# A recurrent network's TensorE program, written as loops over its steps

## The chip, the cores and the metric

The kernel runs on all 8 cores of one Trainium2 chip. Each core works alone on an eighth of the batch, with all the weights. The metric is the device time in microseconds of the slowest core.

## The reference

Two recurrences run one after the other over 64 time steps, on 64 rows of 512 values. The first is a GRU; its output is added to its input. The second is an ODE step of fourth order whose drive is that sum; it has four stages, each with a tanh and a 512 x 512 product:

```
gi = x @ W_ih + b_ih;  gh = h @ W_hh + b_hh          # GRU, step t
r = sigmoid(i_r + h_r);  z = sigmoid(i_z + h_z);  n = tanh(i_n + r * h_n)
h = (1 - z) * n + z * h;   drive = x + h
dq = q - q**3 / 3 - p + drive + tanh(q) @ coupling.T + bias   # 4 times a step, at 4 stages
dp = 0.08 * (q + 0.7 - 0.8 * p)
q, p = clip(q + 0.01 / 6 * (dq1 + 2 * dq2 + 2 * dq3 + dq4)), clip(p + ...)
out[t] = drive + q
```

Stage s + 1 needs the q of stage s, and a step needs the q and h of the step before, so nothing can run ahead except the input projection gi.

## The kernel before

**Layout.** A core has 8 rows of the batch. The 512 values lie on 128 partitions in K = 4 blocks, so that h or q is a tile of 128 x 32. A product of a 512 x 512 matrix is 4 x 4 blocks of 128 x 128 weights. For accuracy every float32 operand is split into two float16 parts, hi and lo. A product takes 16 matmuls with the lo weights (32 columns) and 16 with the hi weights (40 columns, both parts of the vector), each with its own weight load: 32 pairs of a load and a matmul.

**A step on TensorE.** The program is written out for all 64 steps. Step t runs `coupling(t, 0)`, `gate_r`, `coupling(t, 1)`, `gate_n`, `coupling(t, 2)`, `gate_z`, `coupling(t, 3)` (L412 to L421), seven products of 32 pairs. The gates belong to the GRU of step t + 1 and fill the time in which the other engines turn the sums of a stage into the next tanh. The input projection of 16 later steps is cut into 12 pieces of 8 matmuls (`project`, L371); one piece follows the fourth coupling in 12 of every 16 steps, 36 times in all (`piece_of`, L223). The first 16 steps are projected ahead of the loop.

**The other engines.** ScalarE takes the tanh of q in two halves (`tanh`, L463) and h's hi part (`hidden_hi`, L451). VectorE makes hi and lo parts of the tanh, in the order hi of half 0, hi of half 1, lo of half 0, lo of half 1 (L645, L649), the lo part of h (`hidden_lo`, L589), the sums of the gates, and the new q out of the coupling's sums (`stage_end`, L683). GpSimd adds what is not urgent. SyncE loads everything in the first 35 us and stores four steps at a time.

**Order.** Each engine's program is written by hand. Engines wait on semaphores that count up and never down, one for each product of an operation, against a value that grows with the step (`i + 1` in L321, `u + 1` in L338). TensorE also waits on sums of VectorE that free the accumulators it is about to overwrite: `z_sum_ready` (L349), `n_hidden_ready` (L353), `r_sum_ready` (L357), and the second half's q of the stage before, `q_ready[1]` (L324). A wait is carried by the next instruction where that has room; where two waits meet, as ahead of each gate, one becomes an instruction of its own in the engine's sequencer (L338 in the profile).

Of the kernel before, what the change touches and what calls it, by code (L numbers as in the profile page):

```python
# [5 lines left out]
P = 128  # L6
# [56 lines left out]
CHUNK = 16  # L63


def gru_rk4_kernel(nc, x_in, cond_in, wih_in, whh_in, cpl_in, bih_in, bhh_in, bias_in, out):
# [21 lines left out]
    with ExitStack() as ctx:  # L88
# [75 lines left out]

        gi_summed, gi_part_ready, gi_ready = sem("gi_summed"), sem("gi_part_ready"), sem("gi_ready")

        h_hi_ready, h_lo_ready, h_ready = sem("h_hi_ready"), sem("h_lo_ready"), sem("h_ready")
        r_done, z_done, n_done = sem("r_done"), sem("z_done"), sem("n_done")
        r_low_ready, r_sum_ready, r_ready = sem("r_low_ready"), sem("r_sum_ready"), sem("r_ready")
        z_low_ready, z_sum_ready, z_ready = sem("z_low_ready"), sem("z_sum_ready"), sem("z_ready")  # L170
        n_low_ready, n_hidden_ready, n_reset_ready, n_sum_ready = sem("n_low_ready"), sem("n_hidden_ready"), sem("n_reset_ready"), sem("n_sum_ready")
        n_ready, h_minus_n_ready, z_part_ready = sem("n_ready"), sem("h_minus_n_ready"), sem("z_part_ready")

        th_hi_ready, th_ready, th_lo_ready, rk_done = pair("th_hi_ready"), pair("th_ready"), pair("th_lo_ready"), pair("rk_done")
        q_ready, q_loaded = pair("q_ready"), sem("q_loaded")
        given_ready = [None] + [sem(f"given{s}_ready") for s in (1, 2, 3)]
        sq_ready, part_ready, rest_ready = sem("sq_ready"), sem("part_ready"), sem("rest_ready")
# [114 lines left out]
        @block.tensor  # L292
        def _(pe):
            def products(ps, i, w, w_cols, v16, k, first=False, last=False):

                weights, is_hi = w
                start = 0 if is_hi else B
                return nc.tensor.matmul(ps[:, i * W16:(i + 1) * W16 - start], weights[:, k, w_cols:w_cols + P],  # L298
                                        v16[:, k, start:W16], start=first, stop=last, skip_group_check=True)

            def coupling_blocks(w, ks, out_half, first=False, last=False):


                weights, is_hi = w
                groups = slice(0, 5) if is_hi else slice(1, 5)
                moving = slice(0, W16) if is_hi else slice(0, 4 * B)
                mm = None
                for i in range(HALF_K):
                    for k in ks:
                        m = out_half * HALF_K + i  # L310
                        mm = nc.tensor.matmul(th_sums(out_half)[:, groups, i * B:(i + 1) * B], weights[:, k, m * P:(m + 1) * P],  # L311
                                              th16[:, k, moving].rearrange("p (g b) -> p g b", b=B),
                                              start=first and i == 0 and k == ks[0],
                                              stop=last and i == HALF_K - 1 and k == ks[-1], skip_group_check=True)
                return mm

            def coupling(t, s):
                i = 4 * t + s
                half0, half1 = range(HALF_K), range(HALF_K, K)
                hi, lo = (cpl_hi, True), (cpl_lo, False)  # L320
                pe.wait_ge(th_hi_ready[0], i + 1)  # L321
                coupling_blocks(lo, half0, 0, first=True)
                if i > 0:
                    pe.wait_ge(q_ready[1], i)  # L324
                coupling_blocks(lo, half0, 1, first=True)
                pe.wait_ge(th_hi_ready[1], i + 1)
                coupling_blocks(lo, half1, 0)
                coupling_blocks(lo, half1, 1)
                pe.wait_ge(th_lo_ready[0], i + 1)
                coupling_blocks(hi, half0, 0)  # L330
                pe.wait_ge(th_lo_ready[1], i + 1)
                coupling_blocks(hi, half1, 0, last=True).then_inc(rk_done[0], 1)
                coupling_blocks(hi, half0, 1)
                coupling_blocks(hi, half1, 1, last=True).then_inc(rk_done[1], 1)

            def gate(u, gate_cols, ps, done):

                pe.wait_ge(h_hi_ready, u + 1)  # L338
                for m in range(K):
                    for k in range(K):  # L340
                        products(ps, m, (whh_lo, False), gate_cols + m * P, h16, k, m == 0 and k == 0)
                pe.wait_ge(h_lo_ready, u + 1)
                for m in range(K):
                    for k in range(K):
                        mm = products(ps, m, (whh_hi, True), gate_cols + m * P, h16, k, last=m == K - 1 and k == K - 1)
                mm.then_inc(done, 1)

            def gate_r(u):
                pe.wait_ge(z_sum_ready, u)  # L349
                gate(u, 0, ps_rz, r_done)  # L350

            def gate_n(u):
                pe.wait_ge(n_hidden_ready, u)  # L353
                gate(u, 2 * GATE, ps_n, n_done)

            def gate_z(u):
                pe.wait_ge(r_sum_ready, u + 1)  # L357
                gate(u, GATE, ps_rz, z_done)

            def project_block(g, k, start):  # L360

                c, m = piece(g)
                steps = slice(c * CHUNK, (c + 1) * CHUNK)
                at = gi_cols(g, 0)
                both = gi_bank(g)[:, 2 * CB * (g % 2 if g < M3 else 0):][:, 0:2 * CB].rearrange("p (c n) -> p c n", c=2)
                nc.tensor.matmul(both, wih_hi[:, k, m * P:(m + 1) * P], x16[:, k, :, steps, :].rearrange("p c t b -> p c (t b)"),  # L366
                                 start=start, stop=False, skip_group_check=True)
                return nc.tensor.matmul(at, wih_lo[:, k, m * P:(m + 1) * P], x16[:, k, 1, steps, :].rearrange("p t b -> p (t b)"),
                                        start=False, stop=k == K - 1, skip_group_check=True)

            def project(g):  # L371

                pe.wait_ge(gi_ready, g)
                if piece(g)[1] == 0:
                    pe.wait_ge(x_lo_ready, 2 * K * (piece(g)[0] + 1))
                for k in range(K):
                    mm = project_block(g, k, k == 0)
                mm.then_inc(gi_summed, 1)


            pe.wait_ge(x_lo_ready, 2 * K)
            for k in range(K):
                for m in range(M3):
                    if m % (M3 // 2) == 0:
                        pe.wait_ge(wih_lo_ready, 2 * k + m // (M3 // 2) + 1)
                    mm = project_block(m, k, k == 0 and m % 2 == 0)
                    if k == K - 1:
                        mm.then_inc(gi_summed, 1)


            def first_gate(k, gate_cols, ps, done):
                for m in range(K):
                    products(ps, m, (whh_lo, False), gate_cols + m * P, h16, k, k == 0 and m == 0)
                    mm = products(ps, m, (whh_hi, True), gate_cols + m * P, h16, k, last=k == K - 1 and m == K - 1)
                if k == K - 1:
                    mm.then_inc(done, 1)

            pe.wait_ge(h_lo_ready, 1)
            pe.wait_ge(gi_ready, 6)
            for k in range(K):  # L400
                pe.wait_ge(whh_lo_ready, 2 * k + 1)
                first_gate(k, 0, ps_rz, r_done)
                pe.wait_ge(whh_lo_ready, 2 * k + 2)
                first_gate(k, 2 * GATE, ps_n, n_done)
                first_gate(k, GATE, ps_gi, z_done)
            pe.wait_ge(cpl_lo_ready, K)
            pe.wait_ge(gi_ready, M3)
            for t in range(T):


                u = t + 1
                coupling(t, 0)  # L412
                if u < T:
                    gate_r(u)
                coupling(t, 1)
                if u < T:
                    gate_n(u)
                coupling(t, 2)
                if u < T:
                    gate_z(u)  # L420
                coupling(t, 3)  # L421
                for g in piece_of(t):
                    project(g)

        @block.scalar
        def _(act):
# [23 lines left out]

            def hidden_hi(u):  # L451
                act.wait_ge(h_ready, u) if u else act.wait_ge(cond_loaded, 16)
                nc.scalar.activation(h16[:, :, HI], by_block(h[:, :]), ACT.Copy, scale=H_SCALE).then_inc(h_hi_ready, 1)

            def gate_tanh(u, dst, src, src_ready, done, scale):
                act.wait_ge(src_ready, u + 1)
# [95 lines left out]
        def _(dve):  # L552
# [34 lines left out]
                   ALU.add, gi_ready)  # L587

            def hidden_lo(u):  # L589
                dve.wait_ge(h_hi_ready, u + 1)  # L590
                fma(h16[:, :, LO], by_block(h[:, :]), H_SCALE, h16[:, :, HI], h_lo_ready, ALU.subtract)

            def gate_low(u, summed, ps, low_part, low_done, add, join=GATE_JOIN):

# [48 lines left out]
            def tanh_hi(t, s, a):  # L643
                dve.wait_ge(th_ready[a], 4 * t + s + 1)
                nc.vector.tensor_scalar(th16[:, blocks(a), TH_HI], by_block(ps_th[a][:, 0:HB]), TH_SCALE[s], None,  # L645
                                        op0=ALU.mult).then_inc(th_hi_ready[a], 1)

            def tanh_lo(t, s, a):
                dve.wait_ge(th_hi_ready[a], 4 * t + s + 1)  # L649
                fma(th16[:, blocks(a), TH_LO], by_block(ps_th[a][:, 0:HB]), TH_SCALE[s], th16[:, blocks(a), TH_HI], th_lo_ready[a],  # L650
                    ALU.subtract)

            def clip_q(t):
# [316 lines left out]
```

## Time and profile before

| | |
|---|---|
| median of 3 runs | 469.38 us (466.97 to 470.88) |
| profiled execution | 469.08 us; span of its slowest core 467.3 us |
| spans of the 8 cores | 463.2 to 467.3 us |
| TensorE: matmuls, weight loads | 14,720 and 14,720; busy 90% and 86% of the span |
| VectorE, ScalarE, GpSimd | busy 89%, 63%, 62% |
| start-up until the first clip of q (L656) | 41.1 us on the slowest core |

The span is the time from the first to the last instruction of a core. A busy matmul row overlaps with its neighbours, since matmuls are pipelined; the row of the weight loads (PEld) shows the pace at which pairs are issued. "Issue" as the releaser of an idle stretch means that the profile shows nothing that the engine waited for. Names ending in q (PEldq, SPq) are the sequencers, which run ahead of their engines.

### The profile page before, as it was taken

To read this page: it belongs to the slowest core of one execution; us is meant where nothing else is said; L and a number is where in the kernel's file an instruction comes from. 1 tells how busy PE (TensorE), PEld (TensorE's weight loads), DVE (VectorE), ACT (ScalarE), POOL (GpSimd) and SP (SyncE) were. 2 spreads that over 40 slices of the span, in tenths; PEclk is the share of its full clock that TensorE was granted. 3 is DMA by queue.
4 is the path that set the end of the run, shared out by engine and by line. 5 is a ranking of instruction groups with operands and counts; after the bars stand their busy time and mean duration, and the time that the engine had idled before them with its cause. 6 is when DMAs were issued, how large, how long until landed. Compare 5 with 4: busy or idle time off the path is not lost.

```text
span 467.3 us, 36855 instructions; the slowest of 8 cores (463.2 to 467.3 us)
## 1 busy us (share of the span) xinstructions
PE 418.8 (90%) x14720; PEld 401.4 (86%) x14720; DVE 415.4 (89%) x3274; ACT 295.1 (63%) x1759; POOL 289.9 (62%) x1220
## 2 busy tenths in 40 slices
PE   1649899999998899999998899999999889888985
PEld 1539899999998899999998899899999888888984
DVE  3799998999899998998899998899999998899986
ACT  4776666666666666666666666666666665656663
POOL 0117766766676666666666666666676667666763
PEclk9957888888888889999999999999999999899997
DMA  8960000000000000000000000000000000000000
GB/s 202 301 221 6 5 11 6 11 4 6 13 5 11 5 11 6 5 12 6 11 6 11 4 11 6 5 11 7 11 6 10 7 5 11 6 10 7 11 5 9
DMA packets 6508, 11.83 MB, mean 25 GB/s; under 512 B 1216, under 2 KB 3264, under 8 KB 6336
## 3 DMA queue, kind: packets, MB, share of 16 engines
q1 hardware_dynamic: 6336, 9.47, 7.0%
q8 instruction: 116, 1.90, 1.7%
q14 instruction: 56, 0.46, 0.4%
HBM read 8.42 MB, written 1.05 MB: 20 GB/s over the span
## 4 chain that ended last, share of the span: by engine, by line
PE 56%; DVE 19%; POOL 8%; issue 6%; ACT 4%; SPq 3%; DMA 3%; DVEq 0%; POOLq 0%
PE ps_chain L311 32%; PE ps_rz L298 14%; PE ps_n L298 7%; DVE th L645 3%; DMA cpl_raw<-cpl_in 3%; PE ps_gi L366 2%; DVE q L689 2%; POOL y L846 2%; POOL given_base L843 2%; DVE th L555 2%; DVE z_part L559 2%; ACT z_tanh L457 1%; SPq L281 1%; DVE ps_chain L555 1%; POOL q_step_e L843 1%
## 5 line engine op out<-in xcount | busy, mean ns | idle before, releaser
L311 PE MATMUL ps_chain<-th,cpl_lo 128*128 128x32 f16 x4096 | 147.2, 177 | 25.4 <-DVE th L645 19.0
L311 PEld LDWEIGHTS ps_chain<-th,cpl_lo 128*128 128x128 f16 x4096 | 122.7, 96 | 37.3 <-DVE th L645 29.4
L311 PE MATMUL ps_chain<-th,cpl_hi 128*128 128x40 f16 x4096 | 143.9, 180 | 0.9 <-issue 0.7
L311 PEld LDWEIGHTS ps_chain<-th,cpl_hi 128*128 128x128 f16 x4096 | 121.8, 96 | 1.4 <-issue 1.2
L466 ACT ACTIVATE ps_th<-q 128x16 f32<-128x16 f32 x384 | 61.4, 180 | 65.7 <-DVE q L689 63.3
L645 DVE TENSOR_SCALAR th<-ps_th 128x16 f16<-128x16 f32 x512 | 81.2, 174 | 6.3 <-ACT ps_th L466 5.0
L689 DVE TENSOR_REDUCE q<-ps_chain 128x16 f32<-128x48 f32 x384 | 68.9, 205 | 15.0 <-PE ps_chain L311 11.7
L298 PE MATMUL ps_rz<-h,whh_lo 128*128 128x32 f16 x2032 | 72.2, 177 | 7.2 <-DVE gi L562 4.8
L298 PE MATMUL ps_rz<-h,whh_hi 128*128 128x40 f16 x2032 | 72.5, 180 | 1.3 <-issue 1.0
L555 DVE SCALAR_TENSOR_TENSOR th<-ps_th,th 128x16 f16<-128x16 f32 x512 | 71.2, 171 | 0.0
L298 PEld LDWEIGHTS ps_rz<-h,whh_lo 128*128 128x128 f16 x2032 | 61.1, 96 | 8.1 <-issue 6.4
L298 PEld LDWEIGHTS ps_rz<-h,whh_hi 128*128 128x128 f16 x2032 | 61.1, 96 | 1.9 <-issue 1.7
L846 POOL TENSOR_TENSOR y<-q,b 128x32 f32<-128x32 f32 x64 | 18.7, 293 | 67.5 <-DVE q L656 67.5
L843 POOL TENSOR_TENSOR b_sum<-b_sum,b_term 128x32 f32<-128x32 f32 x126 | 32.3, 256 | 28.6 <-ACT b_term L478 23.6
L478 ACT ACTIVATE y_kappa<-y 128x32 f32<-128x32 f32 x128 | 29.0, 226 | 26.6 <-POOL y L846 24.2
L470 ACT ACTIVATE sq<-q 128x32 f32<-128x32 f32 x192 | 40.9, 213 | 0.0
L555 DVE SCALAR_TENSOR_TENSOR ps_chain<-part,given 128x32 f32<-128x32 f32 x192 | 39.0, 203 | 0.1
L559 DVE SCALAR_TENSOR_TENSOR part<-sq,q 128x32 f32<-128x32 f32 x192 | 37.9, 198 | 0.0
L298 PE MATMUL ps_n<-h,whh_lo 128*128 128x32 f16 x1024 | 36.6, 177 | 1.3 <-DVE whh_lo L555 1.3
L689 DVE TENSOR_REDUCE q_raw<-ps_chain 128x16 f32<-128x48 f32 x128 | 26.2, 205 | 11.9 <-PE ps_chain L311 6.4
L298 PE MATMUL ps_n<-h,whh_hi 128*128 128x40 f16 x1024 | 36.6, 180 | 0.0
L846 POOL TENSOR_TENSOR y<-q,b_next 128x32 f32<-128x32 f32 x128 | 32.2, 252 | 2.4 <-DVE q L689 2.0
(95 smaller groups left out, 941.3 us busy)
## 6 DMA issues: line engine op xcount, KB each, us to landing
wih_raw<-wih_in SPq DMA_DIRECT2D x8, 384.0 KB, 9.9
whh_raw<-whh_in SPq DMA_DIRECT2D x8, 384.0 KB, 11.8
x<-x_in SPq DMA_DIRECT2D x4, 256.0 KB, 12.8
cpl_raw<-cpl_in SPq DMA_DIRECT2D x4, 256.0 KB, 13.6
out<-x SPq DMA_DIRECT2D x16, 64.0 KB, 1.6
h<-cond_in SPq DMA_DIRECT2D x1, 16.0 KB, 10.2
bih<-bih_in SPq DMA_DIRECT2D x1, 6.0 KB, 9.1
bhh<-bhh_in SPq DMA_DIRECT2D x1, 6.0 KB, 8.8
```

What stands on the lines that cost most here:

```text
L298: return nc.tensor.matmul(ps[:, i * W16:(i + 1) * W16 - start], weights[:, k, w_cols:w_cols + P], v16[:, k, start:W16], start=first, stop= ...
L311: mm = nc.tensor.matmul(th_sums(out_half)[:, groups, i * B:(i + 1) * B], weights[:, k, m * P:(m + 1) * P], th16[:, k, moving].rearrange("p ...
L366: nc.tensor.matmul(both, wih_hi[:, k, m * P:(m + 1) * P], x16[:, k, :, steps, :].rearrange("p c t b -> p c (t b)"), start=start, stop=Fals ...
L466: nc.scalar.activation(ps_th[a][:, 0:HB], stage_input(s)[:, cols(a)], ACT.Tanh, scale=1 / UNIT).then_inc(th_ready[a], 1)
L470: nc.scalar.activation(sq[:, :], stage_input(s), ACT.Square, scale=1 / UNIT).then_inc(sq_ready, 1)
L478: nc.scalar.activation(dst, src, ACT.Copy, scale=factor).then_inc(done, 1)
L555: nc.vector.scalar_tensor_tensor(out=dst, in0=a, scalar=c, in1=add, op0=ALU.mult, op1=op1).then_inc(done, 1)
L559: nc.vector.scalar_tensor_tensor(out=dst, in0=a, scalar=c, in1=factor, op0=ALU.add, op1=ALU.mult).then_inc(done, 1)
L645: nc.vector.tensor_scalar(th16[:, blocks(a), TH_HI], by_block(ps_th[a][:, 0:HB]), TH_SCALE[s], None, op0=ALU.mult).then_inc(th_hi_ready[a], 1)
L689: nc.vector.tensor_reduce(dst, to_sum(a), axis=mybir.AxisListType.X, op=ALU.add).then_inc(q_ready[a], 1)
L843: nc.gpsimd.tensor_tensor(dst, a, b_, ALU.add).then_inc(done, 1)
L846: nc.gpsimd.tensor_tensor(dst, a, b_, ALU.subtract).then_inc(done, 1)
```

## The change

TensorE's program becomes a sequence of loops whose body is one step: for each of the three chunks projected inside, a loop of the steps without a projection (3 or 4 of them) and a loop of the 12 steps with one; then a loop of the last 16 steps with gates; then four couplings. That is seven copies of the body in place of 63. Inside a loop a wait can't grow with the step, so the parts of tanh and of h are counted on one semaphore each (`th_parts`, `h_parts`), and TensorE takes the counts back with an instruction of its own: 4 in each coupling, 2 in the first gate. The waits on VectorE's sums, on `gi_ready` and on `x_lo_ready` in the projection are left out. The projection takes its weight columns from the loop's counter, `bass.ds(m * P, P)`. The other engines' work and its order stay; their increments and one wait of VectorE (`tanh_lo`) go to the new semaphores.

```diff
-            def coupling(t, s):
-                i = 4 * t + s
+            def coupling():
                 half0, half1 = range(HALF_K), range(HALF_K, K)
                 hi, lo = (cpl_hi, True), (cpl_lo, False)
-                pe.wait_ge(th_hi_ready[0], i + 1)
+                pe.wait_ge(th_parts, 1)
                 coupling_blocks(lo, half0, 0, first=True)
-                if i > 0:
-                    pe.wait_ge(q_ready[1], i)
                 coupling_blocks(lo, half0, 1, first=True)
-                pe.wait_ge(th_hi_ready[1], i + 1)
+                pe.wait_ge(th_parts, 2)
                 coupling_blocks(lo, half1, 0)
                 coupling_blocks(lo, half1, 1)
-                pe.wait_ge(th_lo_ready[0], i + 1)
+                pe.wait_ge(th_parts, 3)
                 coupling_blocks(hi, half0, 0)
-                pe.wait_ge(th_lo_ready[1], i + 1)
+                pe.wait_ge(th_parts, 4)
+                pe.sem_inc(th_parts, -4)
                 coupling_blocks(hi, half1, 0, last=True).then_inc(rk_done[0], 1)
...
-            def gate(u, gate_cols, ps, done):
-                pe.wait_ge(h_hi_ready, u + 1)
+            def gate(gate_cols, ps, done, first=False):
+                if first:
+                    pe.wait_ge(h_parts, 1)
...
-                pe.wait_ge(h_lo_ready, u + 1)
+                if first:
+                    pe.wait_ge(h_parts, 2)
+                    pe.sem_inc(h_parts, -2)
...
-            def gate_r(u):
-                pe.wait_ge(z_sum_ready, u)
-                gate(u, 0, ps_rz, r_done)
-            def gate_n(u):
-                pe.wait_ge(n_hidden_ready, u)
-                gate(u, 2 * GATE, ps_n, n_done)
-            def gate_z(u):
-                pe.wait_ge(r_sum_ready, u + 1)
-                gate(u, GATE, ps_rz, z_done)
...
-            def project(g):
-                pe.wait_ge(gi_ready, g)
-                if piece(g)[1] == 0:
-                    pe.wait_ge(x_lo_ready, 2 * K * (piece(g)[0] + 1))
+            def project(c, m):
+                steps = slice(c * CHUNK, (c + 1) * CHUNK)
+                both = ps_gi[:, 0:2 * CB].rearrange("p (c n) -> p c n", c=2)
                 for k in range(K):
-                    mm = project_block(g, k, k == 0)
+                    nc.tensor.matmul(both, wih_hi[:, k, bass.ds(m * P, P)], x16[:, k, :, steps, :].rearrange("p c t b -> p c (t b)"),
+                                     start=k == 0, stop=False, skip_group_check=True)
+                    mm = nc.tensor.matmul(ps_gi[:, 0:CB], wih_lo[:, k, bass.ds(m * P, P)],
+                                          x16[:, k, 1, steps, :].rearrange("p t b -> p (t b)"),
+                                          start=False, stop=k == K - 1, skip_group_check=True)
                 mm.then_inc(gi_summed, 1)
...
-            for t in range(T):
-                u = t + 1
-                coupling(t, 0)
...
+            def step():
+                coupling()
+                gate(0, ps_rz, r_done, first=True)
+                coupling()
+                gate(2 * GATE, ps_n, n_done)
+                coupling()
+                gate(GATE, ps_rz, z_done)
+                coupling()
+            at = 0
+            for c in range(1, CHUNKS):
+                first_piece = next(t for t in range(T) if piece_of(t) == [c * M3])
+                with nc.tensor.Fori(at, first_piece):
+                    step()
+                with nc.tensor.Fori(0, M3) as m:
+                    step()
+                    project(c, m)
+                at = first_piece + M3
+            with nc.tensor.Fori(at, T - 1):
+                step()
+            for _ in range(4):
+                coupling()
...
             def tanh_hi(t, s, a):
                 dve.wait_ge(th_ready[a], 4 * t + s + 1)
                 nc.vector.tensor_scalar(th16[:, blocks(a), TH_HI], by_block(ps_th[a][:, 0:HB]), TH_SCALE[s], None,
-                                        op0=ALU.mult).then_inc(th_hi_ready[a], 1)
+                                        op0=ALU.mult).then_inc(th_parts, 1)
             def tanh_lo(t, s, a):
-                dve.wait_ge(th_hi_ready[a], 4 * t + s + 1)
-                fma(th16[:, blocks(a), TH_LO], by_block(ps_th[a][:, 0:HB]), TH_SCALE[s], th16[:, blocks(a), TH_HI], th_lo_ready[a],
+                dve.wait_ge(th_parts, a + 1)
+                fma(th16[:, blocks(a), TH_LO], by_block(ps_th[a][:, 0:HB]), TH_SCALE[s], th16[:, blocks(a), TH_HI], th_parts,
                     ALU.subtract)
```

## Rows read from the trace of the kernel before

**Rows 1.** Busy time of two engines, share of the span, instructions (page, part 1).
```profile
PE 418.8 (90%) x14720; PEld 401.4 (86%) x14720; DVE 415.4 (89%) x3274; ACT 295.1 (63%) x1759; POOL 289.9 (62%) x1220
```

**Rows 2.** Chain of waits by engine (page, part 4), shares of the span.
```profile
PE 56%; DVE 19%; POOL 8%; issue 6%; ACT 4%; SPq 3%; DMA 3%; DVEq 0%; POOLq 0%
```

**Rows 3.** The clip of q, cores 4, 5, 7: times min/median/max, first and last start.
```profile
L656 DVE TENSOR_SCALAR q<-q_raw x64: 169/170/181, 42.5 to 460.4; 128x32 f32<-128x32 f32 x64
...
L656 DVE TENSOR_SCALAR q<-q_raw x64: 170/172/181, 41.1 to 464.5; 128x32 f32<-128x32 f32 x64
...
L656 DVE TENSOR_SCALAR q<-q_raw x64: 170/172/181, 43.1 to 463.5; 128x32 f32<-128x32 f32 x64
```

**Rows 4.** Waits of the loads, core 5: waiter <- releaser: total us, times, longest.
```profile
PEld ps_rz L298 <- issue: 8.2, 11, 5.0
PEld ps_chain L311 <- issue: 3.5, 10, 0.5
```

**Rows 5.** The same on core 4.
```profile
PEld ps_rz L298 <- issue: 5.7, 4, 4.9
...
PEld ps_chain L311 <- issue: 0.5, 3, 0.2
PEld ps_gi L368 <- issue: 0.3, 1, 0.3
PEld ps_n L298 <- issue: 0.2, 1, 0.2
```

**Rows 6.** Order of time, core 5, a gate: start us, us, engine, what, idle before.
```profile
112.22 0.25 PEld L298 LDWEIGHTS ps_rz<-h,whh_lo 128*128 128x128 f16 x7 [0.37 <-issue]
```

**Rows 7.** Windows: stretch, us, busy us (count) by engine, granted clock, DMA.
```profile
287.78:295.64 7.87, 7.36 (x255) 6.96 (x254) 6.80 (x56) 4.82 (x30) 5.05 (x22) 1.00 0.02 4
```

**Rows 8.** DMA queues of instructions, PE's and the others' (page, part 3): packets, MB, share.
```profile
q8 instruction: 116, 1.90, 1.7%
q14 instruction: 56, 0.46, 0.4%
```

**Rows 9.** PE's separate waits: all of core 5, one of its, one of core 0.
```profile
L338 PEldq EVENT_SEMAPHORE  x189: 51/51/51, 34.7 to 455.1; - x189
...
L338 PEldq EVENT_SEMAPHORE  x1: 51/51/51, 202.3 to 202.3; - x1
...
L338 PEldq EVENT_SEMAPHORE  x1: 51/51/51, 439.5 to 439.5; - x1
```

**Rows 10.** Order of time, core 5, the end of a step without projection.
```profile
376.36 0.29 DVE L555 SCALAR_TENSOR_TENSOR th<-ps_th,th 128x16 f16<-128x16 f32 x2
...
376.69 0.47 PEld L311 LDWEIGHTS ps_chain<-th,cpl_hi 128*128 128x128 f16 x16
...
377.93 0.50 PEld L311 LDWEIGHTS ps_chain<-th,cpl_lo 128*128 128x128 f16 x16 [0.77 <-DVE th L645]
```

**Rows 11.** Order of time, core 5, from a projection into the next step.
```profile
200.96 0.10 PEld L366 LDWEIGHTS ps_gi<-x,wih_hi 128*128 128x128 f16 x1
...
201.47 0.10 PEld L368 LDWEIGHTS ps_gi<-x,wih_lo 128*128 128x128 f16 x1
201.56 0.17 DVE L645 TENSOR_SCALAR th<-ps_th 128x16 f16<-128x16 f32 x1
...
201.78 0.50 PEld L311 LDWEIGHTS ps_chain<-th,cpl_lo 128*128 128x128 f16 x16 [0.21 <-DVE th L645]
...
201.96 0.25 DVE L555 SCALAR_TENSOR_TENSOR th<-ps_th,th 128x16 f16<-128x16 f32 x2
...
202.21 0.47 PEld L311 LDWEIGHTS ps_chain<-th,cpl_hi 128*128 128x128 f16 x16
```

**Rows 12.** Order of time, core 0, loads where nothing was queued ahead.
```profile
439.47 0.10 PEld L311 LDWEIGHTS ps_chain<-th,cpl_hi 128*128 128x128 f16 x1 [0.39 <-issue]
439.56 0.43 PEld L298 LDWEIGHTS ps_rz<-h,whh_lo 128*128 128x128 f16 x14
```

**Rows 13.** Bytes moved by core 5's DMA, 112.0 to 114.8 us in 40 slots.
```profile
GB/s 0 0 0 0 0 0 0 0 0 0 0 0 0 0 0 0 0 0 234 0 0 0 0 0 0 0 0 0 0 0 0 117 0 0 0 0 0 0 0 0
```

More of the change, by code:

```diff
@@ L165, in gru_rk4_kernel @@
         gi_summed, gi_part_ready, gi_ready = sem("gi_summed"), sem("gi_part_ready"), sem("gi_ready")
-        h_hi_ready, h_lo_ready, h_ready = sem("h_hi_ready"), sem("h_lo_ready"), sem("h_ready")
+        h_parts, h_ready = sem("h_parts"), sem("h_ready")
         r_done, z_done, n_done = sem("r_done"), sem("z_done"), sem("n_done")
@@ L172, in gru_rk4_kernel @@
         n_ready, h_minus_n_ready, z_part_ready = sem("n_ready"), sem("h_minus_n_ready"), sem("z_part_ready")
-        th_hi_ready, th_ready, th_lo_ready, rk_done = pair("th_hi_ready"), pair("th_ready"), pair("th_lo_ready"), pair("rk_done")
+        th_parts, th_ready, rk_done = sem("th_parts"), pair("th_ready"), pair("rk_done")
         q_ready, q_loaded = pair("q_ready"), sem("q_loaded")
@@ L396, in first_gate @@
                     mm.then_inc(done, 1)
-            pe.wait_ge(h_lo_ready, 1)
+            pe.wait_ge(h_parts, 2)
+            pe.sem_inc(h_parts, -2)
             pe.wait_ge(gi_ready, 6)
@@ L407, in _ @@
             pe.wait_ge(gi_ready, M3)
-            for t in range(T):
-                u = t + 1
-                coupling(t, 0)
[L413 to L423, printed above, removed]
+            def step():
[19 more added lines that the diff above has]
+                coupling()
         @block.scalar
@@ L452, in hidden_hi @@
                 act.wait_ge(h_ready, u) if u else act.wait_ge(cond_loaded, 16)
-                nc.scalar.activation(h16[:, :, HI], by_block(h[:, :]), ACT.Copy, scale=H_SCALE).then_inc(h_hi_ready, 1)
+                nc.scalar.activation(h16[:, :, HI], by_block(h[:, :]), ACT.Copy, scale=H_SCALE).then_inc(h_parts, 1)
             def gate_tanh(u, dst, src, src_ready, done, scale):
@@ L589, in hidden_lo @@
             def hidden_lo(u):
-                dve.wait_ge(h_hi_ready, u + 1)
-                fma(h16[:, :, LO], by_block(h[:, :]), H_SCALE, h16[:, :, HI], h_lo_ready, ALU.subtract)
+                dve.wait_ge(h_parts, 1)
+                fma(h16[:, :, LO], by_block(h[:, :]), H_SCALE, h16[:, :, HI], h_parts, ALU.subtract)
             def gate_low(u, summed, ps, low_part, low_done, add, join=GATE_JOIN):
```

## The prediction

> **What bounds the kernel now.** I read the busy shares first. PE is busy for 90% of the span and DVE for 89% [rows 1], so neither has room, and the chain of waits puts 56% of the span on PE and 19% on DVE [rows 2]. Then the steps. The clip of q runs once a step (64 times), so its first and last start give the length of 63 steps: on core 4 from 42.5 to 460.4, 417.9 us; on core 5, the slowest, from 41.1 to 464.5, 423.4 us; on core 7 420.4 us [rows 3]. All cores do the same work, so the 5.5 us between cores 4 and 5 are a disturbance and not work. The waits of the weight loads say which: loads whose idle ends in "issue" (nothing to wait for) add up, without the one long case of the start-up in the row of ps_rz, to 3.5 + 8.2 - 5.0 = 6.7 us on core 5 [rows 4] and to 0.5 + 5.7 - 4.9 + 0.3 + 0.2 = 1.8 us on core 4 [rows 5]. A look at one: the loads of a gate are cut at 112.22, seven of its 16 come after 0.37 us of nothing [rows 6]. Between two such cuts, at 287.78 and 295.64, lie 254 loads and 255 matmuls [rows 7], some 512 instructions, so the cuts fall on a grid. The grid is that of the instruction fetch: queue q8 moved 116 packets, 1.90 MB, so 16.4 KB or 256 instructions of 64 bytes each [rows 8], and 116 x 256 = 29,700 is PE's program (14,720 loads, as many matmuls, 189 separate waits [rows 9] and little else). So PE stops at some of its crossings from one 256-instruction block to the next, where the instructions queued ahead of it run out before the sequencer is done with the crossing. After the start-up there are about 112 crossings; the stops differ from core to core.
>
> **What the fetch costs in time.** Between cores 4 and 5, 4.9 us more of "issue" idle go with 5.5 us more of steps: 1.12 us for one. At that slope core 4's 1.8 us are worth 2.0 us, and the steps without any stop would take 417.9 - 2.0 = 415.9 us. DVE's 89% is in that number: it is what is left when PE never starves.
>
> **The change part by part.**
> Loops. The body of a step is 7 x 64 loads and matmuls, 5 counts taken back and two loop instructions, some 455 slots, 1.8 blocks. Seven copies, the three with a projection a little longer, and the last four couplings, are about 3,430 slots: 13 crossings into new code in place of 112. If a body stays in the instruction memory while it repeats, 13/112 of the present mean loss remains. I take the mean loss as that between cores 4 and 5, (2.0 + 7.5)/2 = 4.7 us, which leaves 0.6 us. Steps: 415.9 + 0.6 = 416.5 us. Over the start-up nothing changes: its code stays straight. The slowest core is then the one that starts its steps last: core 7, at 43.1, and with core 5's 467.3 - 464.5 = 2.8 us behind the last clip [rows 3] the span is 43.1 + 416.5 + 2.8 = 462.4 us. The profiled execution took 469.08 us at a span of 467.3, 1.8 us around it; so 464.2 us before costs.
>
> Back edges, plain steps. An addition and a branch sit behind the fourth coupling. There PE idles 0.77 us for the next tanh [rows 10], so they cost nothing in 27 of the 63 steps (without the cover, some 0.1 to 0.2 us each).
>
> Back edges and register addresses, projection steps. In 36 steps the eight loads of the projection get their address from a register, and the branch follows. On the engine the projection runs from 200.96 to its last load at 201.47 and the next coupling starts at 201.78, after 0.21 us of waiting for DVE [rows 11]: 0.82 us from the first load to the next coupling's. The sequencer is ahead by the 12 pairs behind the last wait, 0.3 us, so it has about 1.1 us for eight addresses, eight loads, an addition and a branch. No row shows a register instruction or a taken branch. Nearest are the sequencer's own semaphore instructions, 51 ns each [rows 9], and one that ran with nothing queued ahead: on core 0, between a load at 439.47 and the next at 439.56, where 0.025 us is the pace (15 loads to the next in 0.47 - 0.10 us, [rows 11]) [rows 9, 12]. Bounds: nothing, if they fit in 1.1 us; upward 0.09 us for each of 16 plus 0.14 us for the loop's end, 1.58 - 1.1 = 0.5 us a step, 17 us. Nearest is 51 ns for an address and as much for its load: 0.82 + 0.14 = 0.96 us, which fits. I take nothing and keep the 17 us for rival A.
>
> Counts taken back. Each coupling gets a semaphore instruction that waits for the fourth part and subtracts 4. Until now the wait stood on a load and lay in the engine's queue; now the sequencer stands there, and what is queued behind it is 12 pairs and everything after. It is tightest in the first coupling of a step: DVE's two low parts end at 202.21, a semaphore is seen 0.05 us later (the high part ends at 201.73, the load starts at 201.78), the semaphore instruction adds 0.09 us, so the load could start at 202.35; it is due as the fifth of those from 202.21 on, at 202.31 [rows 11]. That is 0.04 us late, 63 x 0.04 = 2.5 us if all of it counts, and nothing if the next tanh, for which PE waits anyway, absorbs it. A fourth coupling has more room: low parts done at 376.65, fifth load at 376.79 [rows 10], 0.14 us where 0.05 + 0.09 are needed, and I take the second and third to be like it. I take 0.3 us, since PE waits for DVE once more in the next two couplings, and keep 0 and 2.5.
> The one count of h parts per step stands behind 16 pairs that were free to run: nothing, and 0.07 x 63 = 4 us if its cover were gone.
>
> Dropped waits. 189 semaphore instructions of 51 ns go, but they ran ahead of the engine: that of the first gate at 202.3, when the 12 last pairs of the coupling (0.3 us) were still to start [rows 9, 11]: nothing; without that cover they would be worth 189 x 0.07 = 13 us, which these rows exclude. The waits on DVE's sums had all been met before the parts of h or tanh that PE also waits for: nothing. DVE's own instructions and their order do not change. SP's, POOL's and DMA queues carry nothing new; some 100 fetches of 1.1 us are gone from engines that idle after 35 us: nothing.
>
> Sum: 464.2 + 0.3 = **464.5 us**, 4.6 us under the profiled 469.08, which is 0.3 under the median of 469.38.
>
> **A rule that speaks against the loops.** What the trace shows is one fetch per block and none repeated [rows 8], because nothing jumps. The Trainium skill (Runtime: NRT & Kernel Launch, Instruction fetch mechanics) says that fetch ahead is purely sequential and that a taken branch to code outside the two blocks held stalls for a fetch. A body of 1.8 blocks would by that rule miss on every back edge. The same skill (Advanced Engine Details and Errata, ISA Cache) gives TensorE 128 KB, four times the other engines; by that the body would stay. No run so far shows either. By the first the sum would be the time of rival B, by the second it is the 464.5 above.
>
> **The rivals.**
> A. The sequencer cannot keep up in the projection (slower). Place: the eight register-addressed loads, then the branch. It decides once an address and its load take over (1.1 - 0.14)/8 = 0.12 us. At 0.14 (51 ns and 0.09) the step is 0.16 us longer, 6 us; at 0.18, 17 us: 470 to 482 us, take 475. For it: PE has only 0.21 us to spare there, and 0.09 us is seen where nothing is queued. Against: 51 ns for most of such instructions. Chance 0.15.
> B. Every back edge fetches (much slower). A fetch packet takes 1.7% x 16 x 467.3 / 116 = 1.10 us [rows 8], and it starts in the 19th slot of 0.07 us from 112.0, 1.04 us after the crossing at 112.22 [rows 13]: 2.1 us for a miss. Of 56 back edges 23 are plain, with 0.77 + 0.3 us of cover, and 33 follow a projection, with 0.21 + 0.3: 23 x 1.0 + 33 x 1.6 = 76 us, 541 us. For it: nothing in the trace says how many blocks are held. Against: PE's blocks are twice the size of the other engines' (0.46 MB in 56 packets is 8.2 KB [rows 8]), so more is kept for PE. Chance 0.07.
> C. The loops do not remove the stops, because the sequencer loses the time at any crossing and not by fetching. Then 1.8 crossings a step go on as before: 469.1 plus the 0.3 us of cost, about 469.4 us. For it: the stop at 112.22 ends 1.04 us before the fetch even starts [rows 6, 13]. Against: preparing that fetch is itself what a crossing would do, and a block held needs none. Chance 0.08.
> Forecast 0.70, between 461.5 (no costs, an early start of the steps) and 470.
>
> **How the numbers follow.** A measurement of this kernel can tell about 1% from no change, 464.7 to 474.1 us. Of the forecast's 0.70, whose value is just under the lower bound, 0.44 lies under it and 0.26 (costs of 0.2 us or more above those taken) within. A gives 0.06 within and 0.09 slower, C 0.08 within, B 0.07 slower. Faster 0.44, same 0.40, slower 0.16. The range 461.5 to 474 leaves out B, the upper half of A, and some 0.04 below.
>
> **What would show it.** Right: q8 at 25 to 35 packets; "issue" idle of the loads after 41 us under 1 us on every core; the steps' length within 1.5 us between all cores, near 417 us; in projection steps still some idle before the first coupling, released by DVE. Counts too dear: the fifth cpl_hi load of the first coupling late by 0.04 us and the steps 2.5 us longer in sum. A: idle of "issue" between the last ps_gi load and the next coupling in 36 steps and not in the others. B: over 56 more q8 packets. C: few q8 packets, yet cuts of 0.2 to 0.6 us once or twice a step. I am wrong altogether if the steps without any stop are longer than 415.9 us for a cause that I have not named.

## The result and the profile after

Over 38 runs of each on one chip the changed kernel takes 470.45 us (469.24 to 471.97) and the kernel before 469.03 us (466.97 to 470.88). The ratio is 1.0036, 95% interval 1.0026 to 1.0045: a little slower, within the 1% that I had called no change. I had forecast 464.5 us, a gain of 1%. The time lies inside the range of 461.5 to 474, but the sign is wrong: the interval lies wholly above 1.

The page of the changed kernel's slowest core, busy times and PE's queue of instructions:

```profile
span 468.7 us, 37440 instructions; the slowest of 8 cores (467.0 to 468.7 us)
PE 413.8 (88%) x14720; PEld 398.4 (85%) x14720; DVE 415.4 (89%) x3274; ACT 298.9 (64%) x1759; POOL 290.9 (62%) x1220
...
q8 instruction: 15, 0.25, 0.2%
```

The fetches fell from 116 [rows 8] to 15. The cores now lie within 1.7 us of each other, where they were 4.1 us apart. The weight loads' waits (waiter, releaser, total us, times, longest) show what became of the stops:

```profile
PEld ps_chain L313 <- DVE th L651: 30.9, 54, 0.8
...
PEld ps_chain L313 <- issue: 3.0, 1, 3.0
...
PEld ps_rz L300 <- issue: 0.3, 1, 0.3
```

Both cases of "issue" lie in the first 41 us, the start-up. After it this core has none, where core 5 had 6.7 us before [rows 4], and the other cores have 0.2 us at most. So the stops at the crossings are gone, as forecast, and the kernel is still no faster. The clip of q says where the time went. Its rows (times min/median/max, first and last start) for the whole, for 12 steps with a projection, and for 12 steps without one:

```profile
L662 DVE TENSOR_SCALAR q<-q_raw x64: 170/172/183, 44.0 to 465.9; 128x32 f32<-128x32 f32 x64
...
L662 DVE TENSOR_SCALAR q<-q_raw x13: 170/172/173, 165.2 to 247.1; 128x32 f32<-128x32 f32 x13
...
L662 DVE TENSOR_SCALAR q<-q_raw x13: 170/172/173, 355.5 to 433.8; 128x32 f32<-128x32 f32 x13
```

The 63 steps take 421.9 us, not my 416.5, and on the eight cores 421.9 to 422.5: they are as equal as I had said (within 1.5 us), at another length. Twelve plain steps take 78.3 us, and twelve with a projection 81.9 us. For the same stretches core 4 before, the one with the fewest stops, shows:

```profile
L656 DVE TENSOR_SCALAR q<-q_raw x13: 170/171/173, 162.8 to 242.9; 128x32 f32<-128x32 f32 x13
...
L656 DVE TENSOR_SCALAR q<-q_raw x13: 170/170/171, 349.9 to 428.2; 128x32 f32<-128x32 f32 x13
```

That is 80.1 and 78.3 us. The plain steps are as fast as the undisturbed ones ever were; all that is lost is lost in the steps with a projection. The order of time of one (start us, us, engine, what, idle before):

```profile
205.25 0.10 PEld L372 LDWEIGHTS ps_gi<-x,wih_hi 128*128 x1
...
205.38 0.10 PEld L372 LDWEIGHTS ps_gi<-x,wih_hi 128*128 x1
...
205.57 0.10 PEld L372 LDWEIGHTS ps_gi<-x,wih_hi 128*128 x1
...
205.69 0.10 PEld L374 LDWEIGHTS ps_gi<-x,wih_lo 128*128 x1
...
205.84 0.17 DVE L651 TENSOR_SCALAR th<-ps_th 128x16 f16<-128x16 f32 x1
...
205.92 0.10 PEld L374 LDWEIGHTS ps_gi<-x,wih_lo 128*128 x1
...
206.40 0.48 PEld L313 LDWEIGHTS ps_chain<-th,cpl_lo 128*128 128x128 f16 x16 [0.38 <-DVE th L651]
```

From the first load of the projection to the next coupling's it is 206.40 - 205.25 = 1.15 us, where it was 0.82 [rows 11]. The idle 0.38 us is put down to VectorE's tanh, but that part was done at 205.84 + 0.17 = 206.01, and 0.05 us later the load could have gone. It waited 0.34 us longer for something that the row does not name. ("DVE" in the brackets is VectorE. My sign for rival A was idle of "issue" at this place; the profile gives it the last semaphore's name in its stead.) The sequencer's own instructions in that stretch name it (times min/median/max, first and last start):

```profile
L372 PEldq FUSED_REGOPS  x4: 46/46/46, 205.0 to 205.7; - x4
...
L374 PEldq ALU_OP  x4: 32/32/36, 205.1 to 205.9; - x4
...
L422 PEldq ALU_OP  x1: 32/32/32, 206.0 to 206.0; - x1
...
L422 PEldq COMPARE_BRANCH  x1: 215/215/215, 206.1 to 206.1; - x1
...
L422 PEldq MOVE  x1: 29/29/29, 206.3 to 206.3; - x1
```

Eight address instructions alternate with the loads from 205.0 on. They run until 205.9, then come the addition, a branch of 215 ns, and a move; only then is the next load issued. The sequencer, not the tanh, ends last. This is the place and the mechanism of rival A.

Not all of the 0.33 us reaches the steps: 81.9 against 79.7 us for twelve, in the next section, is 0.18 us a step. Compared with that run, the coupling behind the projection, from its first load to the next gate's, is 0.045 us shorter in the changed kernel, and the stretch from the second gate's first load to the third coupling's is 0.10 us shorter, in the mean of the 36 steps. TensorE starts later and waits less for the tanh there.

### The profile page after: what moved, and what is told of

Same layout as the page of the kernel before. It is cut to its first block, busy times and chain, and to the rows that moved or that the text cites. A ratio compares the mean times of both kernels' runs of the same rounds, so it can differ in the third digit from the quotient of the medians.

```text
span 468.7 us, 37440 instructions; the slowest of 8 cores (467.0 to 468.7 us)
## 1 busy us (share of the span) xinstructions
PE 413.8 (88%) x14720; PEld 398.4 (85%) x14720; DVE 415.4 (89%) x3274; ACT 298.9 (64%) x1759; POOL 290.9 (62%) x1220
## 4 chain that ended last, share of the span: by engine, by line
PE 44%; DVE 33%; POOL 5%; issue 5%; ACT 4%; DVEq 0%; POOLq 0%
PE ps_chain L313 27%; PE ps_n L300 9%; PE ps_rz L300 9%; DVE th L651 5%; DVE q L695 4%; DVE th L561 4%; ACT z_tanh L463 3%; DVE z_part L565 3%; DVE b_raw L561 2%; DVE ps_chain L561 2%; DVE q_raw L695 2%; DVE part L565 2%; DVE e L561 1%; DVE z_sum L561 1%; DVE z_low L561 1%
## 5 line engine op out<-in xcount | busy, mean ns | idle before, releaser
L313 PE MATMUL ps_chain<-th,cpl_lo 128*128 128x32 f16 x4096 | 143.7, 177 | 31.8 <-DVE th L651 20.4
L472 ACT ACTIVATE ps_th<-q 128x16 f32<-128x16 f32 x384 | 62.8, 183 | 75.8 <-DVE q L695 72.2
L651 DVE TENSOR_SCALAR th<-ps_th 128x16 f16<-128x16 f32 x512 | 81.9, 174 | 4.5
L300 PE MATMUL ps_rz<-h,whh_hi 128*128 128x40 f16 x2032 | 71.5, 179 | 0.2 <-PEq L349 0.2
L561 DVE SCALAR_TENSOR_TENSOR ps_chain<-part,given 128x32 f32<-128x32 f32 x192 | 40.3, 210 | 0.1
L852 POOL TENSOR_TENSOR y<-q,b_next 128x32 f32<-128x32 f32 x128 | 32.2, 252 | 11.4 <-DVE q L695 10.6
L565 DVE SCALAR_TENSOR_TENSOR part<-sq,q 128x32 f32<-128x32 f32 x192 | 36.3, 189 | 0.0
L849 POOL TENSOR_TENSOR n_sum<-n_reset,gi 128x32 f32<-128x32 f32 x64 | 16.4, 256 | 27.4 <-DVE n_reset L565 27.1
```

Source lines behind the costliest of these rows:

```text
L472: nc.scalar.activation(ps_th[a][:, 0:HB], stage_input(s)[:, cols(a)], ACT.Tanh, scale=1 / UNIT).then_inc(th_ready[a], 1)
L561: nc.vector.scalar_tensor_tensor(out=dst, in0=a, scalar=c, in1=add, op0=ALU.mult, op1=op1).then_inc(done, 1)
L565: nc.vector.scalar_tensor_tensor(out=dst, in0=a, scalar=c, in1=factor, op0=ALU.add, op1=ALU.mult).then_inc(done, 1)
L849: nc.gpsimd.tensor_tensor(dst, a, b_, ALU.add).then_inc(done, 1)
L852: nc.gpsimd.tensor_tensor(dst, a, b_, ALU.subtract).then_inc(done, 1)
```

## The experiments

Theory S: the address work, the loads from a register and the back edge hold the sequencer in the 36 projection steps. Rivals: R, the back edge alone; K, the counts taken back or the dropped waits, in every step. Four kernels on one chip, on which the kernel before took 468.64 us.

**Fixed columns.**

```diff
-                    project(c, m)
+                    project(c, 0)
```

with the columns written `m * P:(m + 1) * P` in place of `bass.ds(m * P, P)`.

> The changed kernel, but the projection always takes the weight columns of piece 0, at a fixed address; it computes the same piece 12 times per chunk, so the later steps' input projection is left out. Loops, counts and back edges stay. Theory S (eight address computations and register-addressed loads hold the sequencer in the 36 projection steps): those steps fall back to what the fastest core showed without stops before, 238.7 us in sum against 245.8 now, and the time is about 463.5 us, 1.2% under the kernel before. Rival R (the back edge behind the projection is what costs): nothing changes, 470.5 us, projection steps 245.8 us in sum. Rival K (the taken-back counts or the dropped waits cost it in every step): 470.5 us as well, but with the plain steps not at 176 us.

Measured: 464.71 us, ratio 0.9912 (0.9883 to 0.9941). The twelve projection steps of above, on core 1, then the twelve plain ones:

```profile
L662 DVE TENSOR_SCALAR q<-q_raw x13: 170/172/172, 162.5 to 242.2; 128x32 f32<-128x32 f32 x13
...
L662 DVE TENSOR_SCALAR q<-q_raw x13: 170/172/172, 349.6 to 427.9; 128x32 f32<-128x32 f32 x13
```

79.7 us in place of 81.9, and 78.3 as before for the plain steps, with loops, counts and back edges in place. R falls as the sole cause: a back edge behind a projection at fixed addresses is covered. K falls for the loops. The time came 1.2 us above my figure.

**Early addresses.** The same work as in the changed kernel, but the address instructions of one k stand behind each of four products of the step.

```diff
-            def step():
+            def step(early=lambda k: None):
                 coupling()
+                early(0)
                 gate(0, ps_rz, r_done, first=True)
                 coupling()
+                early(1)
                 gate(2 * GATE, ps_n, n_done)
+                early(2)
                 coupling()
+                early(3)
                 gate(GATE, ps_rz, z_done)
...
+            def address(m, k):
+                for w in (wih_hi, wih_lo):
+                    nc.tensor.lower_ap(w[:, k, bass.ds(m * P, P)], for_matmul_weights=True)
...
-                    step()
+                    step(lambda k: address(m, k))
                     project(c, m)
```

> The changed kernel with the addresses of the projection's eight loads computed earlier in the step, those of one k behind each of four products, where the sequencer runs 0.3 to 0.4 us ahead of the engine; the loads themselves still take their address from a register, and the back edge stays. Theory S, if the computing is the dear half (0.12 us per load, of which a register instruction shows 0.03 to 0.05 and frees about as much again): projection steps at 239 to 241 us in sum, 463.5 to 465.5 us. Theory S, if the load from a register is the dear half: only 36 x 0.1 less, about 467 to 468 us. Rivals R and K: 470.5 us, unchanged.

Measured: 463.88 us, ratio 0.9891 (0.9854 to 0.9928), 1.4% under the changed kernel (0.9891 over 1.0036). The end of a projection and the next coupling, on the slowest core:

```profile
202.72 0.10 PEld L372 LDWEIGHTS ps_gi<-x,wih_hi 128*128 x1
...
203.24 0.10 PEld L374 LDWEIGHTS ps_gi<-x,wih_lo 128*128 x1
203.54 0.14 PEld L313 LDWEIGHTS ps_chain<-th,cpl_lo 128*128 128x128 f16 x3 [0.21 <-DVE th L659]
```

It is 0.82 us again, with the 0.21 us of waiting that rows 11 showed: the loads still take their address from a register and the branch still follows, and neither shows any more. The address instructions, now four of 55 ns, run under cover of the products:

```profile
L422 PEldq FUSED_REGOPS  x4: 55/55/55, 197.7 to 200.8; - x4
```

So in the changed kernel it was the sum that did not fit, and taking one part of it out of the projection, the eight address instructions, was enough. Written this way they are also fewer, four for eight loads: the edit moves and halves them, and no run has eight of them in the early place.

**Projection steps written out**, the others in loops:

```diff
-                with nc.tensor.Fori(0, M3) as m:
+                for m in range(M3):
                     step()
                     project(c, m)
```

> The 36 steps with a projection written out with fixed addresses, the 27 others in loops as in the changed kernel, counts taken back in all. Theory S: no address work and no back edge behind a projection, but the crossings into new code come back in 36 of 63 steps: about 75 fetches, stops of some 3 us in the projection steps (242.4 us in sum, as before), plain steps at 176.5: about 467 us. Rival R: the same 467 us. Rival K: 470 us or more.

Measured: 473.51 us, ratio 1.0106 (1.0065 to 1.0148). No theory had this: I expected 467. The projection steps on core 4:

```profile
L662 DVE TENSOR_SCALAR q<-q_raw x13: 170/172/172, 166.1 to 249.2; 128x32 f32<-128x32 f32 x13
```

83.1 us, longer than anything before, although address work and back edges are gone. The stops are the cause: PE's queue of instructions moved 75 packets, as expected, but behind the start-up the loads of core 4 wait 10.9 us for "issue", up to 1.1 us at a time, where the slowest core before waited 6.7 us.

**Counts alone**, no loop at all:

```diff
-                with nc.tensor.Fori(at, first_piece):
+                for _ in range(at, first_piece):
                     step()
...
-            with nc.tensor.Fori(at, T - 1):
+            for _ in range(at, T - 1):
                 step()
```

and the projection steps written out as in the run before.

> No loop at all: the program written out as before, but with the counts on th_parts and h_parts taken back by TensorE and the waits on VectorE's sums dropped. Theory S: 469 us as the kernel before, 116 fetches, stops as before; at most +0.3 us for the counts. Rival K (the sequencer standing in the wait for the fourth part costs 0.04 us in every first coupling, or the missing waits let something collide): +2 us or more, 471 us, projection and plain steps both longer.

Measured: 481.55 us, ratio 1.0256 (1.0198 to 1.0314). The counts and dropped waits, without the loops, cost 2.6% in straight code. On the slowest core the loads' waits for "issue" are:

```profile
PEld ps_chain L313 <- issue: 12.0, 25, 1.5
...
PEld ps_rz L300 <- issue: 6.3, 15, 1.0
...
PEld ps_n L300 <- issue: 1.6, 4, 0.6
```

19.9 us in 44 stops of up to 1.5 us, where the kernel before had 6.7 us with none over 0.5 in the couplings [rows 4]. My theory S, in which counts were free, fell for straight code. Two new ones: Q, an instruction of the sequencer's own (a wait or a count that no load carries) keeps it from running ahead, so that the crossing behind it loses its cover (that is, has fewer instructions queued ahead); and W, the dropped waits let something collide. The next three kernels are the kernel before, written out, with growing counts. They ran on another chip, on which the kernel before took 474.21 us, so only ratios are compared.

**Waits dropped**, and nothing else:

```diff
-                if i > 0:
-                    pe.wait_ge(q_ready[1], i)
...
-                pe.wait_ge(z_sum_ready, u)
...
-                pe.wait_ge(n_hidden_ready, u)
...
-                pe.wait_ge(r_sum_ready, u + 1)
```

with the waits on h's parts kept in the first gate only. (The changed kernel also leaves out the projection's waits; here they stay.)

> The kernel before, written out, with only the waits dropped that the change drops (VectorE's sums, q of the stage before, and h's parts in the second and third gate); the counts grow with the step as before, so no wait or count is an instruction of its own in a step. Theory Q (an instruction of its own keeps the sequencer from running on until every earlier wait is met, so that the crossings into new code are no longer under cover): the 189 separate waits of before are gone, stops shrink, 466 to 469 us, and the 481.6 us of the counts alone come from the counts. Theory W (the dropped waits are what costs 13 us in straight code, the counts are free): about 481 us.

Measured: 470.12 us, ratio 0.9922 (0.9891 to 0.9953). W falls: dropping the waits makes straight code faster by 0.8%. With them go the 189 instructions of their own [rows 9], which is the reason that Q gives; no run parts the two. The time lies above the 466 to 469 us that I expected, on a chip where the kernel before is 1.1% slower too. Whether the stops shrank can't be read off, as there is no trace of the kernel before from this chip.

**A standing wait**: the same, and

```diff
                 pe.wait_ge(th_lo_ready[1], i + 1)
+                pe.sem_inc(marks, 1)
```

> The same, plus one instruction of its own per coupling that carries the wait for the fourth part of the tanh and adds 1 to a semaphore that nobody reads: what the changed kernel's taking back is to the sequencer, but with growing counts. Theory Q: like the counts alone, 478 to 484 us, stops of up to 1 us at the crossings. Theory W, or a cost of the subtraction itself or of the single shared semaphore: no more than 1 us above the run with the waits dropped.

Measured: 480.58 us, ratio 1.0134 (1.0068 to 1.0201).

**A mark without a wait**: the new line above the wait instead of below it, so that the wait stays on the load.

```diff
+                pe.sem_inc(marks, 1)
                 pe.wait_ge(th_lo_ready[1], i + 1)
```

> The same, but the instruction of its own carries no wait: it adds 1 to the unread semaphore just ahead of the load that waits for the fourth part, whose wait stays on the load. Theory Q in its strong form (any instruction of the sequencer's own waits until all earlier waits are met): nearly as slow as with the wait on it, 475 to 482 us. In its weak form (only the wait that stands there holds the sequencer): within 1 us of the run with the waits dropped, since 51 ns are covered by 16 queued pairs.

Measured: 479.75 us, ratio 1.0135 (1.007 to 1.0199). The two are alike, and 2.1% above the waits dropped (1.0134 and 1.0135 over 0.9922). It does not matter whether the instruction carries the wait, as Q in its strong form has it. The stops that the loads of the coupling show on the slowest core, first of the dropped waits, then of the standing wait:

```profile
PEld ps_chain L311 <- issue: 3.2, 9, 0.6
```

```profile
PEld ps_chain L312 <- issue: 9.4, 21, 0.9
```

With the other products' loads and without the start-up, "issue" is 7.7 us, 16.4 us and, on the slowest core of the mark without a wait, 13.3 us. Subtraction and the shared semaphore are not needed for it, as both of these kernels have neither.

The trace of the mark without a wait shows what holds it. The mark stands between the load that waits for the third part of the tanh and the load that waits for the fourth. In the steps there are 2,022 of these marks on the eight cores. None starts earlier than 0.057 us after VectorE's instruction for the third part has ended, and half of them within 0.059 us; in 88% of the cases the fourth part is not yet done. So the mark waits for the wait that an earlier load carries, and not for the later one. In the median 0.28 us are left from the start of the mark to the load behind it, and that is all the lead the sequencer has at this point.

**How long may a body be?** The early-address kernel with a longer body in its last loop:

```diff
-            with nc.tensor.Fori(at, T - 1):
-                step()
+            with nc.tensor.Fori(0, (T - 1 - at) // 8):
+                for _ in range(8):
+                    step()
```

and the same with 4 and 2 in place of 8.

> The early-address kernel, but its last loop runs 2 times over a body of 8 steps (3,600 slots, 14 blocks of 256) in place of 16 times over one. If TensorE's instruction memory kept as much as such a body, 12 to 13 fetches would come on top of the 15 for the first pass alone (28 in all) and the time would stay near 464 to 465 us. If it keeps less: the second pass fetches all again, about 41 packets, with a miss at the back edge of some 2 us and stops at the crossings, 465 to 469 us.

> The early-address kernel with its last loop running 4 times over a body of 4 steps (1,800 slots, 7.1 blocks, touching 8 or 9). The body of 8 steps (14 blocks) fetched 43 packets and paid 5.3 us at its one back edge. If eight blocks are kept and the body touches no more: about 20 packets (15 and 5 or 6 for the longer body), no long step, 464 us on a chip like the first. If fewer are kept: three missed back edges, 15 to 20 us more, and some 40 packets. If it touches nine of eight: a few extra fetches per pass, with or without stops.

> The early-address kernel with its last loop running 8 times over a body of 2 steps (about 900 slots, 3.6 blocks, touching 4 or 5). A body of one step touches 2 or 3 blocks and is kept; one of four steps touches 8 or 9 and paid 5 us at each back edge. If up to eight blocks are kept and the body of four just touched one too many: 17 to 18 packets, no long step, 464 us. If only three are kept: seven missed back edges, 35 us more, over 40 packets.

Measured, one run each on three chips: 475.99, 484.49 and 465.44 us, where the kernel before took 474.21, 468.55 and 479.33 us. PE's queue of instructions, in three fences for bodies of 8, 4 and 2 steps:

```profile
q8 instruction: 43, 0.70, 0.6%
```

```profile
q8 instruction: 47, 0.77, 0.6%
```

```profile
q8 instruction: 17, 0.28, 0.2%
```

A body of 2 steps, 3.6 blocks, stays while it repeats. One of 4, 7.1 blocks, is fetched again at each of its 3 back edges, and so is one of 8 at its single one. The cost of such a back edge is seen in the loads of the body of 4, core 5:

```profile
379.23 0.50 PEld L313 LDWEIGHTS ps_chain<-th,cpl_lo 128*128 128x128 f16 x16 [3.55 <-issue]
382.71 0.45 PEld L300 LDWEIGHTS ps_rz<-h,whh_lo 128*128 128x128 f16 x14 [2.40 <-issue]
```

Two stops, 3.55 and 2.40 us, at one back edge. The three taken branches at the end of this body are recorded with 3.3 to 3.9 us, where those of the bodies of one step take 0.21 to 0.25 us. The steps with such a back edge are 11.4 to 12.6 us long on the eight cores, in place of 6.5. A small part of that is the clock: behind the first stop the granted clock is 0.50 (1.2 GHz) from 379.2 to 385.0 us, where it was 1.00 (2.4 GHz), and sixteen loads there start over 0.42 to 0.52 us in place of 0.40, some 0.6 us in sum. The twelve plain steps that hold two of the three take 92.5 us, against 78.3:

```profile
L671 DVE TENSOR_SCALAR q<-q_raw x13: 170/172/173, 349.2 to 441.7; 128x32 f32<-128x32 f32 x13
```

That is 7.1 us for each: 5.9 of them are the long step (12.55 and 12.25 us here), and 1.2 are spread over the steps that follow, stops at crossings among them. The body of 8 came out above the 465 to 469 us that I expected. On its slowest core the one long step is 6.1 us too long, and some 5 us more lie in the other steps of its two passes, which are straight code with counts taken back, as above. Where between 3.6 and 7.1 blocks the limit lies was not tried.

**The changed kernel and the early addresses side by side**, on a chip where the kernel before took 468.55 us.

> The changed kernel itself beside the early addresses on one chip. Both theories on the projection expect the early addresses 6.5 to 7 us (1.4%) faster, on whatever chip; the two kernels differ in where four register instructions per projection step stand and in nothing else.

> The early-address kernel again, in five rounds: 463.5 to 465 us, since its program does not depend on how fast a fetch is; against the kernel before 1% to 2% faster, the more the slower the chip's fetches make the kernel before.

Measured: 470.60 us, ratio 1.0045 (1.0027 to 1.0064), and 464.34 us, ratio 0.9913 (0.9885 to 0.9941). The 6.3 us between them, a little under the 6.5 to 7 us that I expected, repeat the first measurement (470.45 against 463.88). Over four chips the kernel before lay between 468.6 and 479.3 us (the last from a single run). The loop kernels with no address work in the projection and a body of one or two steps lay at 463.9 to 465.4 on three of these chips.

## Why the prediction was wrong

- **The bound, and the grid of the stops**: right. With the crossings gone the steps without a projection take 78.3 us for twelve, the stop-free pace of core 4, and the early-address kernel takes 415.4 to 417.0 us for its 63 steps, where I worked out 415.9 without any stop and 416.5 with the few that remain. Rival C, stops at any crossing, is out: the bodies still cross 1.8 blocks a step, and the loads show no stops.
- **Fetches**: 15 and not 25 to 35, in the right direction. My own count of slots, 3,430 and some 400 of the start-up, already comes to 15 blocks. Rival B, a fetch on every back edge, is out: a body of one step stays. The rule that code outside two blocks is fetched anew (the Trainium skill, Runtime: NRT & Kernel Launch, Instruction fetch mechanics) does not hold here, as the body of 3.6 blocks shows with its 17 packets. Its other half does: a taken branch to code that is not held stops the engine, and makes the step 4.9 to 6.1 us longer here. The 128 KB that the Trainium skill gives (Advanced Engine Details and Errata, ISA Cache), eight blocks of 16.4 KB, are not contradicted by the body of 7.1 blocks, which can touch nine.
- **The step that failed: "back edges and register addresses, projection steps".** I took 51 ns for an address and as much for its load, 0.96 us in all, and called it a fit for 1.1 us. In the trace the address instructions alone are short, 46 and 32 ns, but they come every 0.12 us (eight from 205.0 to 205.9), each with a load and a matmul between it and the next. What fills the rest of the 0.12 us the trace does not show; the same loads with their addresses ready keep the old pace. The loop's end I priced at 0.14 us; from the last load at 205.92 to the next coupling's at 206.40 it is 0.48, 0.215 of it the branch. Together 0.9 + 0.5 = 1.4 us for 1.1 us of cover: the next coupling starts 0.33 us late, and 0.18 us a step stay, some 6.5 us over 36 steps, for a term that I had put at nothing. I took the duration of one instruction for the spacing of two, and the nearest row for a branch was no branch at all. Rival A had this place, this mechanism and, as its lower case, 470 us; I gave it 0.15. That its 0.16 us a step is so near the 0.18 is partly luck: it has 0.14 us for an address and its load, where 0.12 was measured, 0.14 for the loop's end, where 0.48 was, and nothing won back later in the step.
- **Counts taken back, 0.3 us**: right in loops, as the plain steps at the stop-free pace show; but the 0.04 us that I weighed was not the danger. In straight code the same instructions cost 2% and more. My sum was spared by luck: the loops remove the crossings that they uncover.
- **Dropped waits, "nothing"**: wrong for straight code, where they are worth 0.8%. I argued that the 189 instructions ran ahead of the engine and so cost nothing themselves. By what the marks show, each also waits for earlier waits and so shortens the sequencer's lead at the crossing behind it. That this is where the 0.8% come from is likely and was not shown by itself; what dropping the waits is worth inside the loops was not tried.
- **Chances**: within 1% of no change had 0.40, a little less than faster.

## What to carry to other kernels

Count what an engine's sequencer must do between two of its waits, in spacings and not in record lengths: an instruction of its own, an address from a register or a branch is cheap only while enough work is queued ahead, and what is queued ahead (0.28 us here, in the median, behind a mark) is all the cover there is. When a loop body needs addresses from its counter, compute them early in the body, a few behind each long product, and leave at the loop's end nothing but the branch. In straight code, let waits ride on the engine's instructions; when an idle row names a releaser that was done long before, look at the sequencer's own rows.

## What the runs showed of the hardware that I had not expected

- A mark with no wait on it, 51 ns long and four times a step, costs 2.1% of a straight program, as much as the same mark with a wait. It does not start before the wait of an earlier load is met (never under 0.057 us behind it in 2,022 cases).
- A missed back edge costs 4.9 to 6.1 us in its step and some 1.2 us behind it, more than twice the 2.1 us that I had priced from one packet and its start; two stops are seen, 3.55 and 2.40 us, and the branch itself is recorded with 3.3 to 3.9 us.
- The straight program's time depends on the chip (468.6 to 474.2 us for the kernel before, and 479.3 in a single run on a fourth), the looped one's hardly (463.9 to 465.4 us on three of them).
- Loads from a register, with their addresses ready, run at the pace of loads at fixed addresses: 0.82 us for the projection in both.
